# A decoder layer on one core: expert weights prepared one pipeline step later, with the comparison of targets and GpSimd's scaling of weights moved

## The chip, the cores and the metric

The kernel runs on one core of a Trainium2 chip. The metric is the device time of one execution in microseconds (us); the runs below are repeated executions of the same program. The core has five engines with a queue each: TensorE (PE, with its weight loads as PEld), VectorE (DVE), ScalarE (ACT), GpSimd (POOL) and SyncE (SP, which only starts transfers). An engine takes its instructions in the order in which they were written; engines wait for each other by semaphores.

## The reference, cut to what matters

One decoder layer in float32 over x of 8 sequences (B) x 256 tokens (T) x 256 features (D):

```python
x = layernorm(x + linear_attention(x))           # 16 heads, 64 random features each
x = layernorm(x + cross_attention(x, context))   # rotary, 77 context rows per sequence
x = layernorm(x + ffn(x, index_b, index_t))

def ffn(x, index_b, index_t):
    shared = LN(silu(x @ w1 + b1) * (x @ w2 + b2)) @ w3 + b3
    xm = x[index_b, index_t]                     # 512 chosen tokens
    score, e = top1(sigmoid(expert_gate(xm)) + bias)
    ws, we = softmax([sigmoid(shared_gate(xm)), score])
    h = silu(xm @ ew1[e] + eb1[e]) * (xm @ ew2[e] + eb2[e])
    expert = LN(h, g[e], b[e]) @ ew3[e].T + eb3[e]   # 8 experts, hidden width 128
    return shared.at[index_b, index_t].set(shared[index_b, index_t] * ws + expert * we)
```

## The kernel before, in words

The eight sequences run through a software pipeline of three stages. Stage A does the projections and random features of linear attention; stage B its output projection, the first layer norm, and the queries and scores of cross-attention; stage C the rest of cross-attention, the second norm, the shared feed-forward and the third norm. `step(a, b, c)` writes out, for each engine, stage A of sequence a, B of b and C of c, interleaved by hand. There are ten steps, numbered 0 to 9 by the sequence that stage A takes in. Step 1 (a is 1) is the one that the code calls `second`. Step 8 is `step(None, 7, 6)`, the last but one, without stage A; step 9 is `step(None, None, 7)`, the last. After step 9 each engine runs the expert stage, `stage_d`.

TensorE's share of a step is the function `step` in the block `tensor` (from L562), with helpers such as `queries_T` (L503), `scores` (L532), `probs_T` (L542), `weigh_values` (L551), `rows_times` (L498), `hidden` (L511), `gated_T` (L518) and `shared_out` (L524). VectorE's is at L1112: `gate` (L1055), the score maxima and subtractions (L975, L980), `sum_3` (L1023, its sum at L1030), `normalize` (L1076) and `norm_b` (L1002). ScalarE's is at L848, GpSimd's at L1285 with `rstd` (L1235) and the bias sums (L1241). GpSimd's share of a step runs late: it does the sums of norms that VectorE computes one step further on, so that what stands at the end of its step 1 runs in the middle of step 2 of the others.

The expert stage needs prepared weights. Eight expert output matrices w3 (128 x 256 each) are scaled by the norm's gains on GpSimd into `w3g` (`prep_gpsimd`, L1465, one product of 128 x 2048 at L1469, at the end of GpSimd's step 1). TensorE multiplies them by a centering matrix, two experts into one PSUM bank at a time: four pairs (L1492). It also forms constant rows c3 from the norm's offsets with eight small matmuls and one for the biases (L1498, L1500). ScalarE copies each pair into `w3c` and the constants into `c3` (`prep_scalar`, L1502). Before the change all this stands in step 8, spread over TensorE's queue between the projections of stages B and C; the five pieces use banks 2, 6, 2, 0 and 4 and are chained to ScalarE's copies by the counters p_mm and p_out.

Which of the 512 chosen tokens is written last decides where results go. A matmul spreads all targets over the partitions (`spread_targets`, L1544). VectorE compares them with each partition's own target (`prep_same`, L1548, four instructions of 128 x 512 at L1552), GpSimd masks the result (`prep_rows`, L1474, L1478) and VectorE reduces it (`prep_targets`, L1555). The comparison reads bank 1, which `weigh_values(c, 2)` of step 9 overwrites, so TensorE waits there for it. GpSimd gathers the 512 chosen rows of x2 from memory (`gather_rows`, L1567) once the last x2 is stored (SP, L343), and TensorE's part of the expert stage (`tensor`, L1624) begins by transposing them (L1632).

The line that orders the expert stage behind this work is

```python
pe.wait_ge(self.gather, 16 * MT)
pe.wait_ge(self.p_out, self.PREP + 1)
```

Of the kernel before, what the change touches and what calls it, by code (L numbers as in the profile page):

```python
# [114 lines left out]
def decoder_layer(nc, g, out):  # L115
    ctx = ExitStack()
    with ctx:
# [155 lines left out]
        def steps(eng, step):  # L273
# [4 lines left out]
            with eng.Fori(3, B) as i:  # L278
# [11 lines left out]
                     (bank(2), bank(6), bank(2), bank(0), bank(4)), bank(1))  # L290
# [75 lines left out]
        def _(pe):  # L366
# [195 lines left out]
            def step(a, b, c):  # L562
# [23 lines left out]
                if Cc:  # L586
                    if not Bb:
                        pe.wait_ge(D_.p_out, 4)
                    probs_T(c, 2)
# [44 lines left out]
                if Bb and not A:  # L634
                    D_.prep_tensor(pe, 0)
                if A:
                    if Bb:
                        after(pe, y1_sum, 1, b, 1)
                    norms_T(a)
                if Cc:  # L640
                    if not Bb:
                        after(pe, stz_s, TT, c - 1, TT)
                    after(pe, o_b, 2, c, 2)
                    transpose_rows(obT_bank, ob).then_inc(obT_mm, 1)
# [13 lines left out]
                if Bb and not A:  # L658
                    after(pe, y1_sum, 1, b, 1)
                    D_.prep_tensor(pe, 1)  # L660
# [20 lines left out]
                if Bb and not A:  # L681
                    pe.wait_ge(D_.p_out, 1)
                    D_.prep_tensor(pe, 2)
# [23 lines left out]
                if A:  # L707
                    kv(a, 1)
# [28 lines left out]
                if Bb:  # L737
                    after(pe, s_sub, 4, b, 2)
                    scores(b, 2)
# [36 lines left out]
        def _(act):  # L776
# [71 lines left out]
            def step(a, b, c):  # L848
# [31 lines left out]
                if A:  # L880
                    kq_copy(a, 0, k_bank, k_mm, k_out)
                    kq_square(a, 1, q_bank, q_mm, q_out)
                    kq_copy(a, 1, q_bank, q_mm, q_out)
                    after(act, nT_mm, 1, a, 1)
                    after(act, n_mm, 1, a - 1, 1)
                    cp(halfnT[:], nT_bank[:, 0:P]).then_inc(nT_out, 1)
                if Cc:
# [5 lines left out]
                if Bb:  # L893
                    after(act, xq_mm, 1, b - 1, 1)
                    after(act, x1T_mm, 1, b, 1)
                    cp(x1T[:].rearrange("p t c q -> p (t c q)"), x1T_bank).then_inc(x1T_out, 1)
                if A:
# [3 lines left out]
                if A:  # L901
                    f_epsilon(a, 0)
                if Bb and not A:
                    D_.prep_scalar(act, 1)
                if A:
                    place_keys_values(a)
                    f_exponent(a, 1)
                if Bb and not A:
                    D_.prep_scalar(act, 2)
                if A:  # L910
                    f_epsilon(a, 1)
                if Bb and not A:
                    D_.prep_scalar(act, 3)
# [6 lines left out]
                if Bb and not A:  # L920
                    D_.prep_scalar(act, 4)
# [21 lines left out]
        def _(dve):  # L943
# [168 lines left out]
            def step(a, b, c):  # L1112
# [67 lines left out]
                if A:  # L1180
                    f_maximum(a, 3)
                if Cc:
# [12 lines left out]
                if Bb:  # L1195
                    s_maximum(b, 3)
                    s_subtract(b, 3)
# [8 lines left out]
                if Bb and not A:  # L1206
                    D_.prep_same(dve)
# [24 lines left out]
        def _(pool):  # L1232
# [52 lines left out]
            def step(a, b, c):  # L1285
# [49 lines left out]
class stage_d:  # L1335
# [7 lines left out]
    def __init__(self, nc, sb, spare, sem, g, x2_dram, out, banks, ones, minus_half, cst, rows,  # L1343
# [5 lines left out]
        self.y3_sum, self.ft_out, self.y3_dram, self.y3_stored = y3_sum, ft_out, y3_dram, y3_stored  # L1349
        self.prep_banks = prep_banks  # L1350
# [64 lines left out]
        self.g_w3, self.p_mm, self.p_out = n("g_w3"), n("p_mm"), n("p_out")  # L1415
# [49 lines left out]
    def prep_gpsimd(self, pool):  # L1465
# [15 lines left out]
    def prep_bank(self, k):  # L1481
        return self.prep_banks[k]

    PREP = (NU + 1) // 2
    def prep_tensor(self, pe, k):
        mm = self.nc.tensor.matmul
        if k == 0:
            pe.wait_ge(self.g_w3, 4)
        if k < self.PREP:

            for j, n in enumerate(range(2 * k, min(2 * k + 2, NU))):
                last = mm(self.prep_bank(k)[:, j * D:(j + 1) * D], self.cst[:, C_CTR:C_CTR + P], self.w3g[:, n, :], start=True, stop=True)  # L1492
            last.then_inc(self.p_mm, 1)
            return

        o, part = self.prep_bank(self.PREP)[0:NU, 0:D], 3
        for n in range(part * (k - self.PREP), min(part * (k - self.PREP + 1), NU)):
            mm(o, self.lnb_diag[:, n, :], self.w3[:, n, :], start=n == 0, stop=False)  # L1498
        if k == self.PREP + 2:
            mm(o, self.ident[0:NU, 0:NU], self.b3[:], start=False, stop=True).then_inc(self.p_mm, 1)  # L1500

    def prep_scalar(self, act, k):  # L1502
        act.wait_ge(self.p_mm, k + 1)
        if k < self.PREP:
            u = min(2, NU - 2 * k)
            self.nc.scalar.activation(self.w3c[:, 2 * k:2 * k + u, :].rearrange("p u d -> p (u d)"),
                                      self.prep_bank(k)[:, 0:u * D], ACT.Copy).then_inc(self.p_out, 1)
        else:
            self.nc.scalar.activation(self.c3[:], self.prep_bank(k)[0:NU, 0:D], ACT.Copy).then_inc(self.p_out, 1)
# [114 lines left out]
    def tensor(self, pe):  # L1624
# [4 lines left out]
        pe.wait_ge(self.p_out, self.PREP + 1)  # L1629
# [279 lines left out]
```

## Time and profile before

| | |
|---|---|
| runs, us | 449.86, 451.28, 450.02 (median 450.02) |
| the profiled execution, us | 449.27 |
| its span, first to last instruction, us | 447.5 |
| mean granted TensorE clock of the span | 0.951 |
| PE busy / DVE / ACT / POOL, us of the span | 403.7 / 315.6 / 177.7 / 111.4 |

The profile is one execution, somewhat faster than the median. Times of rows are microseconds from the start of its span. The granted clock is the share of TensorE's full speed that the chip let it have in a stretch: 1.00 is 2.4 GHz and 0.50 is 1.2 GHz. A matmul in float32 shows as two rows, so "x4" at L1492 is a pair of matmuls.

### The profile page before, as it was taken

Reading aid. Unit: us, or ns where it says so; the run is one execution under the profiler, and the core shown is the slowest. Engines: PE = TensorE matmul, PEld = TensorE weight load, DVE = VectorE, ACT = ScalarE, POOL = GpSimd, SP = SyncE. Lnnn points to the kernel's source line nnn. Section 1 sums busy time; section 2 is a strip of 40 time slices with the busy share of each in tenths; the row PEclk is TensorE's granted clock in tenths of the full one; section 3 lists DMA queues with packets and bytes.
Section 4 is the critical chain, followed back from the end, with each engine's and each line's share of the span. In section 5 each row is a group of like instructions: output and inputs, shape, how many; then the busy total and the mean of one; then the engine's idle time right before and its main releaser. Section 6 shows DMA issues by size and latency. Waiting matters only on the chain. (4 is left out here: it accounts for less than half of the span.)

```text
span 447.5 us, 8130 instructions
## 1 busy us (share of the span) xinstructions
PE 403.7 (90%) x2636; PEld 314.0 (70%) x2636; DVE 315.6 (71%) x708; ACT 177.7 (40%) x279; POOL 111.4 (25%) x169
## 2 busy tenths in 40 slices
PE   5899998997999999999999999999999656999980
PEld 4578676976888797788879778886975544555650
DVE  2752497489679967967996796799765923367783
ACT  1622246345535644553564455356333201221210
POOL 3023102006312030331203033120320425342225
PEclk9999999999999999999999999999999955899975
DMA  8901010002012101201200120110100102411000
GB/s 293 353 21 26 6 48 1 1 7 72 2 49 47 33 24 27 73 0 49 52 24 28 24 73 0 49 29 0 48 7 26 48 23 70 97 46 47 23 1 24
DMA packets 26193, 20.95 MB, mean 47 GB/s; under 512 B 13298, under 2 KB 22010, under 8 KB 26043
## 3 DMA queue, kind: packets, MB, share of 16 engines
q1 hardware_dynamic: 24872, 17.83, 13.5%
q0 software_dynamic: 576, 1.31, 1.3%
q10 hardware_dynamic: 722, 1.53, 0.9%
q8 instruction: 11, 0.18, 0.2%
q14 instruction: 12, 0.09, 0.1%
HBM read 13.48 MB, written 6.82 MB: 45 GB/s over the span
## 5 line engine op out<-in xcount | busy, mean ns | idle before, releaser
L793 ACT ACTIVATE phi<-phi 128x1024 f32<-128x1024 f32 x32 | 33.8, 1055 | 34.6 <-DVE phi L969 34.6
L949 DVE TENSOR_REDUCE fmax<-psum 128x16 f32<-128x1024 f32 x32 | 39.0, 1217 | 9.7 <-PE psum L368 9.7
L368 PEld LDWEIGHTS psum<-vbd,prT 128*128 128x128 f32 x320 | 38.4, 191 | 4.5 <-issue 2.1
L1237 POOL TENSOR_SCALAR rs<-mv 128x2 f32<-128x2 f32 x24 | 4.6, 192 | 143.8 <-issue 100.3
L368 PE MATMUL psum<-vbd,prT 128*128 128x68 f32 (+1 forms) x320 | 39.7, 275 | 0.5 <-DVE phi L1552 0.5
L969 DVE TENSOR_TENSOR phi<-psum,shift 128x1024 f32<-128x1024 f32 x32 | 39.1, 1222 | 0.8
L368 PE MATMUL psum<-xT,weights 128*128 128x256 f32 x128 | 33.5, 410 | 5.1 <-DMA xT<-in_xT 5.1
L368 PE MATMUL psum<-projbd,qk 64*128 64x256 f32 x256 | 34.4, 396 | 0.5 <-ACT va L778 0.5
L368 PEld LDWEIGHTS psum<-xT,weights 128*128 128x128 f32 x128 | 25.8, 207 | 9.0 <-issue 5.1
L1644 PE MATMUL psum<-sq,w 128*128 128x512 f32 x64 | 30.8, 626 | 0.7 <-ACT sq L1692 0.7
L778 ACT ACTIVATE prT<-psum 128x512 f32<-128x512 f32 x40 | 22.9, 602 | 19.9 <-PE psum L548 19.7
L978 DVE TENSOR_REDUCE smax<-psum 128x8 f32<-128x616 f32 x32 | 25.4, 793 | 6.8 <-PE psum L368 6.0
L368 PE MATMUL psum<-kvbd,phiqT 128*128 128x96 f32 x256 | 29.7, 274 | 0.0
L368 PEld LDWEIGHTS psum<-kvbd,phiqT 128*128 128x128 f32 x256 | 29.2, 192 | 0.0
L368 PEld LDWEIGHTS psum<-projbd,qk 64*128 64x128 f32 x256 | 22.6, 186 | 9.2 <-issue 6.5
L983 DVE TENSOR_TENSOR pr<-psum,smax 128x616 f32<-128x616 f32 x32 | 25.6, 800 | 2.9
L368 PE MATMUL psum<-ktbd,qT 64*128 64x308 f32 x128 | 24.7, 468 | 2.8 <-DVE phi L969 2.4
L548 PE MATMUL psum<-cst,pr 128*128 128x128 f32 x160 | 22.1, 277 | 3.6 <-ACT pr L802 2.6
L783 ACT ACTIVATE sq<-psum 128x512 f32<-128x512 f32 x16 | 9.5, 594 | 39.4 <-PE psum L368 39.4
L802 ACT ACTIVATE pr<-pr 128x616 f32<-128x616 f32 x32 | 22.8, 712 | 5.8 <-DVE pr L983 5.8
L548 PEld LDWEIGHTS psum<-cst,pr 128*128 128x128 f32 x160 | 17.5, 142 | 9.9 <-DVE z L1058 4.7
L812 ACT ACTIVATE phiqT<-psum 128x1024 f32<-128x1024 f32 x16 | 16.4, 1027 | 18.3 <-PE psum L480 18.3
(186 smaller groups left out, 804.4 us busy)
## 6 DMA issues: line engine op xcount, KB each, us to landing
xT<-in_xT SPq DMA_DIRECT2D x8, 256.0 KB, 2.7
xrow<-in_x SPq DMA_DIRECT2D x8, 256.0 KB, 2.8
w<-in_w_units SPq DMA_DIRECT2D x8, 256.0 KB, 2.7
x_rows<-x SPq DMA_DIRECT2D x8, 256.0 KB, 2.3
y_rows<-y SPq DMA_DIRECT2D x8, 256.0 KB, 2.1
out<-x SPq DMA_DIRECT2D x8, 256.0 KB, 2.1
w_units<-in_w_units SPq DMA_DIRECT2D x1, 1024.0 KB
cst<-in_cst ACTq DMA_DIRECT2D x1, 845.0 KB, 6.8
```

Source lines behind the costliest of these rows:

```text
L368: return nc.tensor.matmul(o, l, r, start=start, stop=stop)
L548: last = nc.tensor.transpose(p_banks[g][:, j * P:(j + 1) * P], pr[:, n // KC, n % KC * P:(n % KC + 1) * P], ident)
L778: return nc.scalar.activation(o, i, ACT.Copy, scale=s)
L783: nc.scalar.activation(sq[:, which].rearrange("p c t -> p (c t)"), bank, ACT.Square, scale=SCALE).then_inc(done, 1)
L793: nc.scalar.activation(f, f, ACT.Exp).then_inc(f_exp, 1)
L802: nc.scalar.activation(pr[:, u, 0:HALF], pr[:, u, 0:HALF], ACT.Exp, scale=SCALE).then_inc(s_exp, 1)
L812: nc.scalar.activation(phiqT[:, t].rearrange("p q t -> p (q t)"), ft_banks[t][:], ACT.Copy, bias=EPS_PHI).then_inc(ft_out, 1)
L949: nc.vector.tensor_reduce(fmax[:, u, :], f_banks[u][:].rearrange("p (h m) -> p h m", m=M), AX_X, ALU.max).then_inc(f_max, 1)
L969: tt(phi[:, u // 2, u % 2, :].rearrange("p (h m) -> p h m", m=M), f_banks[u][:].rearrange("p (h m) -> p h m", m=M), shift[:, u, :].unsquee ...
L978: nc.vector.tensor_reduce(smax[:, u, :].rearrange("p (s j) -> p s j", s=2), banks(s_banks[u][:]), AX_X, ALU.max).then_inc(s_max, 1)
L983: tt(pr[:, u, 0:HALF].rearrange("p (s j k) -> p s j k", s=2, k=LK), banks(s_banks[u][:]), smax[:, u, :].rearrange("p (s j) -> p s j", s=2) ...
L1644: last = mm(H_[k][:, r * NM:(r + 1) * NM], self.w12[k][:, r, c, :], self.xgT[:, c, :], start=c == 0, stop=c == DC - 1)
```

## The change

All four pairs and the constants leave step 8 and go into step 9 (`not A and not Bb`). On TensorE, pairs 0 and 1 stand after `weigh_values(c, 3)`, pair 2 before the output projection of cross-attention, the constants behind that projection, pair 3 after `hidden`. ScalarE places pairs 0 to 2 and the constants; VectorE places pair 3. The banks become 2, 6, 6, 2 and 6. `prep_same` moves up in VectorE's step 8, from behind the last scores to just before `gate`. GpSimd's `prep_gpsimd` moves from the end of its step 1 to before `block_keys`, with the large product as its last instruction. The matmuls, copies and products are the same in number and size.

```diff
-                     (bank(2), bank(6), bank(2), bank(0), bank(4)), bank(1))
+                     (bank(2), bank(6), bank(6), bank(2), bank(6)), bank(1))
...
@@ tensor, step @@
-                    if not Bb:
-                        pe.wait_ge(D_.p_out, 4)
                     probs_T(c, 2)
...
-                if Bb and not A:
-                    D_.prep_tensor(pe, 0)
+                if not A and not Bb:
+                    after(pe, y3_sum, TT, c - 1, TT)
+                    D_.prep_pair(pe, 0)
                 if A:
                     if Bb:
                         after(pe, y1_sum, 1, b, 1)
                     norms_T(a)
+                if not A and not Bb:
+                    D_.prep_pair(pe, 1)
...
-                if Bb and not A:
-                    after(pe, y1_sum, 1, b, 1)
-                    D_.prep_tensor(pe, 1)
+                if not A and not Bb:
+                    pe.wait_ge(D_.p_act, 2)
+                    D_.prep_pair(pe, 2)
                 if Cc:
                     after(pe, obT_out, 1, c, 1)
                     rows_times(wx_bank, obT, w["xo"]).then_inc(wx_mm, 1)
...
-                if Bb and not A:
-                    pe.wait_ge(D_.p_out, 1)
-                    D_.prep_tensor(pe, 2)
+                if not A and not Bb:
+                    pe.wait_ge(D_.p_act, 1)
+                    D_.prep_constants(pe)
...
-                if Bb and not A:
-                    D_.prep_tensor(pe, 3)
...
-                        pe.wait_ge(D_.p_out, 2)
+                        after(pe, y1_sum, 1, b, 1)
                     queries_T(b)
...
-                if Bb and not A:
-                    after(pe, rope_m, 3, b, 3)
-                    for k in range(3):
-                        D_.prep_tensor(pe, D_.PREP + k)
...
-                    if not A:
-                        pe.wait_ge(D_.p_out, 3)
                     scores(b, 1)
...
-                        pe.wait_ge(D_.p_out, 5)
+                        after(pe, rope_m, 3, b, 3)
                     probs_T(b, 0)
...
+                if not A and not Bb:
+                    pe.wait_ge(D_.p_act, 3)
+                    D_.prep_pair(pe, 3)
...
-                        after(pe, y3_sum, TT, c - 1, TT)
+                        pe.wait_ge(D_.p_act, 4)
                     shared_out(c)
@@ scalar, step @@
-                    D_.prep_scalar(act, 0)
...
-                    D_.prep_scalar(act, 4)
...
+                    D_.place_pair_scalar(act, 0)
...
+                    D_.place_pair_scalar(act, 1)
                 if Cc:
...
                     cp(obT[:].rearrange("p t c q -> p (t c q)"), obT_bank).then_inc(obT_out, 1)
...
+                    D_.place_pair_scalar(act, 2)
...
                     cp(x2T[:].rearrange("p t c q -> p (t c q)"), x2T_bank).then_inc(x2T_out, 1)
...
+                    D_.place_constants(act)
@@ vector, step @@
                     f_maximum(a, 3)
+                if Bb and not A:
+                    D_.prep_same(dve)
                 if Cc:
                     gate(c)
...
                     s_maximum(b, 3)
+                if not A and not Bb:
+                    D_.place_pair_vector(dve, 3)
...
-                if Bb and not A:
-                    D_.prep_same(dve)
                 if Cc:
                     sum_3(c)
@@ gpsimd, step @@
                     rstd(c, mvz, mvz_s, 4 * EPS_LN, rsz, rsz_s, y3_sum, TT)
+                if second:
+                    pool.wait_ge(pre_pe, 4 + 4)
+                    D_.prep_gpsimd(pool)
                 if A:
                     block_keys(a)
...
-                if second:
-                    pool.wait_ge(pre_pe, 4 + 4 + 2)
-                    D_.prep_gpsimd(pool)
@@ stage_d @@
         gp.memset(self.lnb_diag[:], 0.0).then_inc(self.g_w3, 1)
-        gp.tensor_tensor(self.w3g[:], self.w3[:], self.lng[:].unsqueeze(2).to_broadcast([P, NU, D]), ALU.mult).then_inc(self.g_w3, 1)
...
+        gp.tensor_tensor(self.w3g[:], self.w3[:], self.lng[:].unsqueeze(2).to_broadcast([P, NU, D]), ALU.mult).then_inc(self.g_w3, 1)
...
+    def prep_constants(self, pe):
+        mm, o = self.nc.tensor.matmul, self.prep_banks[3][0:NU, 0:D]
+        for n in range(NU):
+            mm(o, self.lnb_diag[:, n, :], self.w3[:, n, :], start=n == 0, stop=False)
+        mm(o, self.ident[0:NU, 0:NU], self.b3[:], start=False, stop=True).then_inc(self.p_mm, 1)
...
+    def prep_pair(self, pe, k):
         if k == 0:
             pe.wait_ge(self.g_w3, 4)
...
+        for j in range(2):
+            last = self.nc.tensor.matmul(self.prep_banks[k + k // 3][:, j * D:(j + 1) * D], self.cst[:, C_CTR:C_CTR + P],
+                                         self.w3g[:, 2 * k + j, :], start=True, stop=True)
+        last.then_inc(self.p_mm, 1)
...
+    def place_pair_vector(self, dve, k):
+        dve.wait_ge(self.p_mm, 5)
+        to, bank = self.pair(k)
+        self.nc.vector.tensor_copy(to, bank).then_inc(self.p_dve, 1)
...
         pe.wait_ge(self.gather, 16 * MT)
-        pe.wait_ge(self.p_out, self.PREP + 1)
+        pe.wait_ge(self.p_act, 4)
+        pe.wait_ge(self.p_dve, 1)
```

## Rows read from the trace of the kernel before

**Rows 1.** The page: granted TensorE clock in 40 slices of 11.2 us, in tenths.

```profile
PEclk9999999999999999999999999999999955899975
```

**Rows 2.** Windows: length; busy (x) of PE, PEld, DVE, ACT, POOL; granted clock; DMA share, GB/s.

```profile
356.00:358.00 2.00, 1.18 (x5) 0.82 (x5) 2.00 (x4) 0.60 (x1) 0.33 (x1) 0.50 0.37 131
...
383.00:386.00 3.00, 3.00 (x16) 1.89 (x14) 0.00 (x0) 0.88 (x2) 1.42 (x2) 0.96 0.53 101
```

**Rows 3.** Timeline: start, duration (us), engine, line; steps 2 to 4.

```profile
86.94 0.69 DVE L1015 TENSOR_TENSOR y<-psum,xb 128x512 f32<-128x512 f32 x1 [1.06 <-PE psum L368]
...
103.44 3.61 POOL L1469 TENSOR_TENSOR weights<-w_units,lng_units 128x2048 f32<-128x2048 f32 x1
103.68 3.40 DVE L961 TENSOR_TENSOR shift<-fmax,halfn 128x16 f32<-128x16 f32 x1
...
128.29 0.69 DVE L1015 TENSOR_TENSOR y<-psum,xb 128x512 f32<-128x512 f32 x1 [0.56 <-PE psum L368]
...
145.00 0.97 DVE L961 TENSOR_TENSOR shift<-fmax,halfn 128x16 f32<-128x16 f32 x1
...
167.40 0.69 DVE L1015 TENSOR_TENSOR y<-psum,xb 128x512 f32<-128x512 f32 x1 [0.56 <-PE psum L368]
```

**Rows 4.** Timeline of step 1, where GpSimd's product goes.

```profile
51.17 1.69 DVE L1079 TENSOR_SCALAR x<-y,mv,rs 128x256 f32<-128x256 f32 x2 [1.19 <-POOL rs L1239]
...
56.90 0.18 DVE L961 TENSOR_TENSOR shift<-fmax,halfn 128x16 f32<-128x16 f32 x1
...
74.92 1.36 POOL L1249 TENSOR_TENSOR ktbd<-ktr,cst 128x308 f32<-128x308 f32 x2 [22.54 <-PE psum L368]
```

**Rows 5.** Timeline of step 8, the last but one.

```profile
326.75 1.03 PE L1492 MATMUL psum<-weights,cst 128*128 128x256 f32 x4
...
327.62 1.89 PE L368 MATMUL psum<-weights,obT 128*128 128x256 f32 x8
...
334.29 0.69 DVE L1053 TENSOR_TENSOR qT<-psum,rbqT 128x512 f32<-128x512 f32 x1 [0.16 <-PE psum L507]
...
334.83 3.62 PE L1498 MATMUL psum<-w_units,lnb_diag 128*8 128x256 f32 x16
...
338.91 1.31 PE L368 MATMUL psum<-ktbd,qT 64*128 64x308 f32 x8
...
342.12 0.80 DVE L983 TENSOR_TENSOR pr<-psum,smax 128x616 f32<-128x616 f32 x1
...
342.97 0.79 PE L368 MATMUL psum<-ktbd,qT 64*128 64x308 f32 x4
343.05 0.48 DVE L1058 SCALAR_TENSOR_TENSOR z<-psum,cols,h 128x256 f32<-128x256 f32 x1
...
348.24 2.73 DVE L1552 TENSOR_SCALAR phi<-psum,row_to 128x512 f32<-128x512 f32 x4 [0.24 <-issue]
348.42 0.71 POOL L1239 TENSOR_TENSOR rsz<-rsz,minus_half 128x2 f32<-128x2 f32 x1
...
350.88 0.87 DVE L1030 SCALAR_TENSOR_TENSOR y<-psum,rsz,x2c 128x256 f32<-128x256 f32 x2
```

**Rows 6.** Timeline of step 9, the last, and of the expert stage's first matmuls.

```profile
351.02 2.46 PE L368 MATMUL psum<-vbd,prT 128*128 128x136 f32 x20 [0.53 <-DVE phi L1552]
...
355.50 0.42 DVE L1008 TENSOR_TENSOR ob<-psum,denb 128x256 f32<-128x256 f32 x1
...
356.07 1.09 PE L494 MATMUL psum<-cst,ob 128*128 128x128 f32 x4 [2.58 <-DVE ob L1008]
...
357.90 3.78 PE L368 MATMUL psum<-weights,obT 128*128 128x256 f32 x8 [0.75 <-ACT obT L778]
...
365.51 0.37 SPq L343 DMA_DIRECT2D x_rows<-x  x1
...
373.63 1.91 PE L368 MATMUL psum<-w3c_s,z 128*128 128x256 f32 x4
...
376.92 1.97 PE L1632 MATMUL psum<-cst,pr 128*128 128x128 f32 x8 [1.38 <-DMA pr<-x_rows,src_row]
```

More of the change, by code:

```diff
@@ L702, in step @@
                     kv(a, 0)
-                if Bb and not A:
-                    after(pe, rope_m, 3, b, 3)
-                    for k in range(3):
-                        D_.prep_tensor(pe, D_.PREP + k)
-                if A:
                     kv(a, 1)
@@ L883, in step @@
                     kq_copy(a, 1, q_bank, q_mm, q_out)
+                if not A and not Bb:
+                    D_.place_pair_scalar(act, 0)
+                if A:
                     after(act, nT_mm, 1, a, 1)
@@ L886, in step @@
                     cp(halfnT[:], nT_bank[:, 0:P]).then_inc(nT_out, 1)
+                if not A and not Bb:
+                    D_.place_pair_scalar(act, 1)
                 if Cc:
@@ L896, in step @@
                     cp(x1T[:].rearrange("p t c q -> p (t c q)"), x1T_bank).then_inc(x1T_out, 1)
+                if not A and not Bb:
+                    D_.place_pair_scalar(act, 2)
                 if A:
                     f_exponent(a, 0)
-                if Bb and not A:
-                    D_.prep_scalar(act, 0)
-                if A:
                     f_epsilon(a, 0)
-                if Bb and not A:
-                    D_.prep_scalar(act, 1)
-                if A:
                     place_keys_values(a)
                     f_exponent(a, 1)
-                if Bb and not A:
-                    D_.prep_scalar(act, 2)
-                if A:
                     f_epsilon(a, 1)
-                if Bb and not A:
-                    D_.prep_scalar(act, 3)
                 if Cc:
@@ L919, in step @@
                     f_exponent(a, 2)
-                if Bb and not A:
-                    D_.prep_scalar(act, 4)
+                if not A and not Bb:
+                    D_.place_constants(act)
                 if A:
@@ L1196, in step @@
                     s_maximum(b, 3)
+                if not A and not Bb:
+                    D_.place_pair_vector(dve, 3)
+                if Bb:
                     s_subtract(b, 3)
@@ L1205, in step @@
                     norm_a(a, 0)
-                if Bb and not A:
-                    D_.prep_same(dve)
                 if Cc:
@@ L1414, in __init__ @@
         self.loaded, self.w12_loaded = n("loaded"), [n("w12_loaded_even"), n("w12_loaded_odd")]
-        self.g_w3, self.p_mm, self.p_out = n("g_w3"), n("p_mm"), n("p_out")
+        self.g_w3, self.p_mm, self.p_act, self.p_dve = n("g_w3"), n("p_mm"), n("p_act"), n("p_dve")
         self.ix_loaded, self.ix, self.keep, self.scatter = n("index_loaded"), n("index"), n("keep"), n("scatter")
@@ L1479, in prep_rows @@
                                          base=j * P, pattern=[[-1, NM]], channel_multiplier=1).then_inc(self.keep, 1)
[L1481 to L1486, printed above, removed]
+    def prep_constants(self, pe):
[3 more added lines that the diff above has]
+        mm(o, self.ident[0:NU, 0:NU], self.b3[:], start=False, stop=True).then_inc(self.p_mm, 1)
@@ L1487, in prep_tensor @@
+    def prep_pair(self, pe, k):
         if k == 0:
             pe.wait_ge(self.g_w3, 4)
[L1489 to L1498, printed above, removed]
@@ L1499, in prep_tensor @@
-        if k == self.PREP + 2:
-            mm(o, self.ident[0:NU, 0:NU], self.b3[:], start=False, stop=True).then_inc(self.p_mm, 1)
-    def prep_scalar(self, act, k):
-        act.wait_ge(self.p_mm, k + 1)
[L1504 to L1509, printed above, removed]
+        for j in range(2):
+            last = self.nc.tensor.matmul(self.prep_banks[k + k // 3][:, j * D:(j + 1) * D], self.cst[:, C_CTR:C_CTR + P],
+                                         self.w3g[:, 2 * k + j, :], start=True, stop=True)
@@ new lines, in prep_pair, with place_constants, pair, place_pair_scalar @@
+        last.then_inc(self.p_mm, 1)
+    def place_constants(self, act):
+        act.wait_ge(self.p_mm, 4)
+        self.nc.scalar.activation(self.c3[:], self.prep_banks[3][0:NU, 0:D], ACT.Copy).then_inc(self.p_act, 1)
+    def pair(self, k):
+        return self.w3c[:, 2 * k:2 * k + 2, :].rearrange("p u d -> p (u d)"), self.prep_banks[k + k // 3]
+    def place_pair_scalar(self, act, k):
+        act.wait_ge(self.p_mm, k + 1)
+        to, bank = self.pair(k)
+        self.nc.scalar.activation(to, bank, ACT.Copy).then_inc(self.p_act, 1)
@@ L1511, in index_link @@
+    def place_pair_vector(self, dve, k):
+        dve.wait_ge(self.p_mm, 5)
+        to, bank = self.pair(k)
+        self.nc.vector.tensor_copy(to, bank).then_inc(self.p_dve, 1)
     def index_link(self, dve, ins, event):
```

## Prediction, made before the result was known

> **What bounds the kernel now.** I read the page's row of granted clock first, then the timeline, because the change touches three short stretches and the mean over 447.5 us says nothing about them. TensorE's clock stands near full up to the last step of the pipeline, is at half through the last step and the start of the expert stage, and then comes back [rows 1, 2]. In the seven full steps the period is 39.11 us, but step 2 takes 41.35 (L1015, 86.94 to 128.29, against 128.29 to 167.40): 2.24 us too much [rows 3]. In that step GpSimd's product L1469 runs from 103.44 for 3.61 us, and VectorE's tiny L961, which starts at 103.68, takes 3.40 us. The same instruction takes 0.97 in step 3, where it meets only a bias sum [rows 3].
>
> In step 8 the preparation stands in TensorE's queue ahead of the scores: L1498 and its successor hold it from 334.83 until the scores start at 338.91, though their queries are ready at 334.98 (L1053, 334.29 plus 0.69) [rows 5]. In step 9 TensorE has nothing from 353.48 until 356.07; the four transposes then take 1.09 us, and the eight matmuls of the output projection 3.78 us, where the same eight took 1.89 in step 8 [rows 5, 6]. From the store of x2 at 365.51 the gathers lead to L1632 at 376.92, and all that follows hangs on that [rows 6].
>
> **GpSimd's product, moved to step 1.** It leaves step 2, whose L961 then meets only the bias sum, as in step 3. L961 alone gives 3.40 less 0.97, 2.43; the period gives 2.24. I take 2.2, as the period holds what other engines absorbed. The new place is behind a bias sum of step 1 that makes VectorE's L1079 last until 52.86 (51.17 plus 1.69). GpSimd's next instruction now starts only at 74.92 after 22.54 us of idleness, so nothing in its queue is late [rows 4]. Started at 52.86, 3.61 us end at 56.47, before the next L961 at 56.90; three tiny instructions go ahead of it, in those 0.43 us. Bounds: nothing, or the 3.2 that L961 lost in step 2 (3.40 less the 0.18 that it takes undisturbed). I take nothing, since L961 at 56.90 is the nearest row. The Trainium skill ("SBUF — State Buffer", "Who interferes with whom") says that the engine that comes first keeps the shared port for its whole instruction, so that a VectorE instruction with two SBUF inputs waits out a GpSimd instruction that reads SBUF. By that page the cost would be just the time by which the product runs past 56.90, so some tenths at most; no row shows the new place. The preparation issues no DMA, and no queue of SP changes.
>
> **Step 8, TensorE.** The pair at 326.75 goes, so the projection moves from 327.62 to about 326.8: 0.8. The two pairs before the queries stand beside VectorE's rotation; I count 0.1. Queries are then ready at 334.1 and, without the constants, the scores start at 334.15: **4.75 earlier** [rows 5]. The copies on ScalarE go from step 8 too; nothing waits for them but those matmuls, so they count nothing.
>
> **Step 8, VectorE.** The comparison L1552, 2.73 us, now comes right after L983 of the second scores (end 342.92, new 338.17). So L1058 starts at 340.95 in place of 343.05: 2.1 earlier, and with it the rest up to the statistics and GpSimd's L1239 (end 349.13, new 347.05). The sum L1030 then no longer sits behind the comparison: it starts at 347.1, not 350.88, **3.78 earlier** [rows 5]. The same holds for the last attention output, L1008: end 352.14 instead of 355.92. TensorE's last weighing, now ending at 353.48, moves by 2.1 and by the 0.53 that it waited for L1552, to 350.85, and is no bound [rows 6]. What is queued behind the comparison is L1058, and TensorE waits for that: a new pause of about 2.5 us (2.73 and 0.48 less the 0.79 of the scores between) [rows 5].
>
> **Step 9.** Two pairs, 1.03 each [rows 5], follow the weighing: to 352.95, so the transposes start 0.7 after they could. TensorE then hardly stops between 350 and 361, so I take full clock: transposes 0.6, ScalarE's copy and hand-over 0.74 (357.16 to 357.90), 0.4 for the third pair, which ends after that copy, then 1.89 for the projection: it ends at 356.6, not 361.68 (357.90 plus 3.78) [rows 5, 6]. That is **5.1**: 3.8 from step 8, and 1.3 of clock less what the pairs cost. From there to the store of x2 are 3.83 us of VectorE and GpSimd, unchanged. The constants (4.1 us) lie beside these 3.83; the 0.3 left over, the fourth pair and the copies delay only the shared feed-forward, which ends some 4 us before the gathered rows land. If the clock were at half, they would need 8.2: that is the third rival. Store to L1632, 11.41 us, is unchanged [rows 6].
>
> **Sum.** 2.2 and 5.1 are 7.3. The profiled execution took 449.27 us (span 447.5 and 1.8 around it), so 442.0; the median of the runs, 450.02, is 0.75 above it, so **442.7**.
>
> **The rivals.** *The pause takes the clock.* After 2.58 us without work the transposes ran at half clock, and the stretch from 356 to 358 has a granted 0.50, which is 1.2 of 2.4 GHz [rows 2, 6]. The new pause in step 8 is as long. Half clock lasted 6.3 us from L1632 on (376.92 to about 383.2, by the 0.96 in 383 to 386) [rows 2, 6]; 6.3 us at half cost 3.1 of TensorE's work, of which some 0.6 is slack before L1008: 2.5, so 445.2. For it speaks the length, against it that work stands close on both sides and that such pauses need not always fall the same way. The Trainium skill ("TensorE: Matmul & The Clock Gate", "HAM oscillation") says that pauses in TensorE's work throttle it and that the start of the next work pays. [...]
>
> *The product stalls step 1 as it did step 2:* 3.2 back, 445.9. Against it stands the 0.43 us of room [rows 4].
>
> *Slower: the pairs do not hold the clock in step 9.* At half clock the pairs take 4.2 (to 355.05), transposes, hand-over and third pair lead to 358.3, the projection ends at 362.1, later than now. The constants then need 8.2 against 3.83 and hold up the shared feed-forward, whose last matmuls now end at 375.54 (373.63 plus 1.91), 13.86 after the projection: 362.1, 13.86, 4.4 and 0.2 for the fourth pair are 380.6. TensorE itself, not the gather, would then release L1632, 3.7 late; less 2.2 that is 1.5 slower, 451.5 [rows 6]. It decides from the point where this queue ends after the gathered rows land. Against it: TensorE has work without a pause there, and such work brought the clock back in 6.3 us.
>
> **How the numbers follow.** Forecast 0.58, the clock falls in the pause 0.27, the stall in step 1 0.07, slower 0.04, gains that cancel to nothing 0.04. A measurement can tell about 0.3%, 1.35 us, from no change. All but the last two are faster by more: 0.92; the same 0.04; slower 0.04. The range: the runs differ by 1.4 (449.86 to 451.28), and a shorter half-clock stretch at L1632 could give up to 2 more, so 440.2; upward it takes in both faster rivals, 446.2.
>
> **What would show it.** Right: L961 of step 2 near 0.97 and L1015 at 39.1 apart; scores of step 8 starting right after L1053; L1030 no longer behind L1552; the projection of step 9 in 1.89, not 3.78; the store of x2 near 358, L1632 near 369.6. A granted clock under 1.00 in step 8 means the first rival; L961 of step 1 over 0.18 the second; 3.78 for the projection the third. The forecast is wrong if the store of x2 moves by less than 5 us.

## The result, and the profile after

The changed kernel takes 442.62 us, median of 4 runs (441.73 to 443.89), beside 450.65 for the kernel before (4 runs): a ratio of 0.983, interval 0.980 to 0.986. A second set, with the experiments, gave 442.87 (6 runs, 442.65 to 444.52), ratio 0.982 (0.979 to 0.986). The forecast was 442.7.

The profiled execution of the first set took 443.47 us (span 441.6); below it is "the profile after". The page's row of granted clock answers to [rows 1]: of the 558 in the last step and at the start of the expert stage (slices 33 to 35) a 9, a 6 and an 8 are left, but two 8s are new, in slices 7 and 31. The 5 of the last slice stands in both.

```profile
PEclk9999998999999999999999999999998996899985
```

Windows of the profile after; columns as in [rows 2]. The stretch from 356 to 358, 0.50 before, is at full clock; step 1 (70 to 74) and step 8 (334 to 337) are now at half, and the start of the expert stage (370 to 377) still is.

```profile
70.00:72.00 2.00, 1.15 (x6) 1.18 (x7) 1.97 (x3) 0.73 (x2) 0.00 (x0) 0.71 0.00 0
72.00:74.00 2.00, 2.00 (x10) 1.67 (x10) 0.80 (x2) 1.50 (x3) 0.00 (x0) 0.50 0.00 0
...
334.00:337.00 3.00, 3.00 (x11) 1.78 (x8) 2.15 (x3) 0.58 (x2) 0.00 (x0) 0.50 0.29 92
...
356.00:358.00 2.00, 2.00 (x11) 0.86 (x10) 0.94 (x4) 0.00 (x0) 0.81 (x2) 1.00 0.00 0
...
370.00:377.00 7.00, 6.20 (x13) 3.40 (x14) 1.09 (x5) 1.20 (x2) 4.72 (x6) 0.50 0.40 118
```

Timeline of the profile after. Lines went from the code above these, so L961 is now L952, L1015 is L1006, L1058 is L1049, L1030 is L1021, L1552 is L1548, L1632 is L1629. The first seven rows answer to [rows 3, 4], the others to [rows 5, 6].

```profile
52.95 3.60 POOL L1467 TENSOR_TENSOR weights<-w_units,lng_units 128x2048 f32<-128x2048 f32 x1
...
56.88 0.18 DVE L952 TENSOR_TENSOR shift<-fmax,halfn 128x16 f32<-128x16 f32 x1
...
70.85 1.09 PE L548 MATMUL psum<-cst,pr 128*128 128x128 f32 x4 [2.06 <-ACT pr L797]
...
88.54 0.69 DVE L1006 TENSOR_TENSOR y<-psum,xb 128x512 f32<-128x512 f32 x1 [1.06 <-PE psum L368]
...
105.28 0.97 DVE L952 TENSOR_TENSOR shift<-fmax,halfn 128x16 f32<-128x16 f32 x1
...
127.49 0.69 DVE L1006 TENSOR_TENSOR y<-psum,xb 128x512 f32<-128x512 f32 x1 [0.56 <-PE psum L368]
...
166.59 0.69 DVE L1006 TENSOR_TENSOR y<-psum,xb 128x512 f32<-128x512 f32 x1 [0.55 <-PE psum L368]
...
332.09 0.63 PE L507 MATMUL psum<-cst,qr 128*128 128x128 f32 x4 [1.53 <-DVE qr L1039]
...
333.50 2.30 PE L368 MATMUL psum<-ktbd,qT 64*128 64x308 f32 x8
...
340.54 0.47 DVE L1049 SCALAR_TENSOR_TENSOR z<-psum,cols,h 128x256 f32<-128x256 f32 x1
...
341.07 0.66 PE L548 MATMUL psum<-cst,pr 128*128 128x128 f32 x4 [1.53 <-DVE z L1049]
...
346.46 0.88 DVE L1021 SCALAR_TENSOR_TENSOR y<-psum,rsz,x2c 128x256 f32<-128x256 f32 x2 [1.22 <-POOL rsz L1233]
...
351.65 0.63 PE L494 MATMUL psum<-cst,ob 128*128 128x128 f32 x4
...
353.27 1.89 PE L368 MATMUL psum<-weights,obT 128*128 128x256 f32 x8
355.09 3.62 PE L1479 MATMUL psum<-w_units,lnb_diag 128*8 128x256 f32 x16
...
358.98 0.37 SPq L343 DMA_DIRECT2D x_rows<-x  x1
...
370.11 1.97 PE L1629 MATMUL psum<-cst,pr 128*128 128x128 f32 x8 [4.34 <-DMA pr<-x_rows,src_row]
...
372.77 6.31 PE L1641 MATMUL psum<-sq,w 128*128 128x512 f32 x8 [0.69 <-ACT sq L1689]
```

**How to read them.** Walk from anchor to anchor. Step 2 lasts 38.95 us (88.54 to 127.49) instead of 41.35: 2.40 gained. But step 1 ended at 88.54, not at 86.94: 1.60 lost, because TensorE waited 2.06 us for the probabilities and came out of the wait at half clock. The same wait stands in the profile before, and there the clock held: the four matmuls behind it took 0.63 us, here 1.09. So the rest of the pipeline runs 0.8 ahead. From the sum that ends step 2 to the transposes of the rotated queries in step 8 (L507) are 204.60 us, 205.36 before: the pair that left. From L507 to the store of x2 (L343) are 26.89 us; before, 31.86. The store is 6.5 us earlier, the gathered rows' first matmuls 6.8 (370.11 against 376.92), and the end of the span 5.9: the first matmuls of the expert stage run at half clock for longer than before.

Three rows of the timeline before that go with these and with the experiments: the wait of step 1, the wait in step 2 that GpSimd's product caused on TensorE, and L507 of step 8.

```profile
70.86 0.63 PE L548 MATMUL psum<-cst,pr 128*128 128x128 f32 x4 [2.06 <-ACT pr L802]
...
108.39 0.79 PE L368 MATMUL psum<-ktbd,qT 64*128 64x308 f32 x4 [2.39 <-DVE phi L969]
...
333.65 0.60 PE L507 MATMUL psum<-cst,qr 128*128 128x128 f32 x4
```

### The profile page after: what moved, and what is told of

It is laid out like the page before. It is cut to its first block, busy times and chain, and to the rows that moved or that the text cites. A ratio compares the mean times of both kernels' runs of the same rounds, so it can differ in the third digit from the quotient of the medians.

```text
span 441.6 us, 8130 instructions
## 1 busy us (share of the span) xinstructions
PE 400.9 (91%) x2636; PEld 312.2 (71%) x2636; DVE 313.8 (71%) x709; ACT 177.4 (40%) x278; POOL 111.3 (25%) x169
## 3 DMA queue, kind: packets, MB, share of 16 engines
q0 software_dynamic: 576, 1.31, 1.2%
q10 hardware_dynamic: 722, 1.53, 1.0%
## 4 chain that ended last, share of the span: by engine, by line
PE 74%; DVE 10%; issue 8%; ACT 4%; DMA 2%; POOL 1%; DVEq 0%; SPq 0%; ACTq 0%; POOLq 0%
PE psum L368 51%; PE psum L1641 6%; PE psum L548 4%; PE psum L494 3%; DVE smax L969 3%; PE psum L1667 2%; PE psum L480 2%; ACT qk L773 1%; PE psum L507 1%; ACT phi L788 1%; DVE pr L1794 1%; DMA weights<-in_w_aq 1%; DMA pr<-x_rows,src_row 1%; PE psum L1479 1%; POOL out L1612 1%
## 5 line engine op out<-in xcount | busy, mean ns | idle before, releaser
L368 PE MATMUL psum<-xT,weights 128*128 128x256 f32 x128 | 32.4, 400 | 5.6 <-DMA weights<-in_w_aq 5.6
L548 PE MATMUL psum<-cst,pr 128*128 128x128 f32 x160 | 22.8, 281 | 4.5 <-DVE z L1049 2.3
L368 PE MATMUL psum<-ktbd,qT 64*128 64x308 f32 x128 | 26.0, 490 | 0.4
L548 PEld LDWEIGHTS psum<-cst,pr 128*128 128x128 f32 x160 | 17.8, 144 | 11.1 <-DVE z L1049 5.7
```

The lines of the kernel that those rows point to most:

```text
L368: return nc.tensor.matmul(o, l, r, start=start, stop=stop)
L548: last = nc.tensor.transpose(p_banks[g][:, j * P:(j + 1) * P], pr[:, n // KC, n % KC * P:(n % KC + 1) * P], ident)
```

## The experiments

Theory: the moves act by the steps of the prediction, and TensorE's pauses take a part back through the clock. Rival: the clock has no part in it, and the rest comes from the comparison's place on VectorE or from the order of the queues. Each move was first made or undone alone, then the pauses were filled one by one.

**1. The product alone** (kernel before, with this edit).

```diff
+                if second:
+                    pool.wait_ge(pre_pe, 4 + 4)
+                    D_.prep_gpsimd(pool)
                 if A:
                     block_keys(a)
...
-                if second:
-                    pool.wait_ge(pre_pe, 4 + 4 + 2)
-                    D_.prep_gpsimd(pool)
...
-        gp.tensor_tensor(self.w3g[:], ...)
...
+        gp.tensor_tensor(self.w3g[:], ...)
```

> The kernel before with GpSimd's product alone moved to step 1. Theory (the parts add up): L961 of step 2 falls from 3.40 to about 0.97 us, the step takes 39.0 instead of 41.35, and the time is 2.2 to 2.4 us under that of before. Rival (the product stalls VectorE in step 1 instead, or the stall was hidden): no change, with a stretched small sum in step 1.

Measured: 447.54 us against 450.32, ratio 0.992 (0.989 to 0.994): 2.8 us. The timeline of this kernel, the product and VectorE's L961 of steps 1 and 2:

```profile
52.30 3.60 POOL L1472 TENSOR_TENSOR weights<-w_units,lng_units 128x2048 f32<-128x2048 f32 x1
...
56.24 0.18 DVE L961 TENSOR_TENSOR shift<-fmax,halfn 128x16 f32<-128x16 f32 x1
...
104.60 0.97 DVE L961 TENSOR_TENSOR shift<-fmax,halfn 128x16 f32<-128x16 f32 x1
```

The product ends at 55.90, before L961 starts, which takes its 0.18: no stall in the new place. Step 2 lasts 38.95 (L1015 at 87.86 and 126.81). In this profile the clock fell in step 1 (0.50 from 72 to 74), which ended 0.92 later than before. The 0.4 above the forecast's 2.4 would fit with what the next run shows; that they come from it isn't shown.

**2. The comparison alone** (kernel before, with this edit).

```diff
                     f_maximum(a, 3)
+                if Bb and not A:
+                    D_.prep_same(dve)
                 if Cc:
                     gate(c)
...
-                if Bb and not A:
-                    D_.prep_same(dve)
                 if Cc:
                     sum_3(c)
```

> The kernel before with VectorE's comparison alone moved up in step 8. Theory (a later scores chain, only paid for because the constants left): the gate starts 2.7 us later, the sum behind it saves 1.7 at the old place, so about 1.0 us slower than before. Rival (the new place is worth something by itself, since TensorE no longer waits 0.53 us for it): 0.5 to 1.7 us faster.

Measured: 452.65 us (10 runs, 451.3 to 454.21), ratio 1.004 (1.002 to 1.007): 2.3 slower, not 1. The timeline has two waits of TensorE, one in step 2 and one in step 8:

```profile
107.63 1.40 PE L368 MATMUL psum<-ktbd,qT 64*128 64x308 f32 x4 [2.38 <-DVE phi L969]
...
348.24 0.66 PE L548 MATMUL psum<-cst,pr 128*128 128x128 f32 x4 [2.24 <-DVE z L1058]
```

and the windows behind the first show half clock (1.2 of 2.4 GHz):

```profile
108.00:110.00 2.00, 2.00 (x7) 1.00 (x6) 1.93 (x4) 1.87 (x3) 0.00 (x0) 0.50 0.40 99
```

The second wait is the comparison's; the clock fell behind it too (0.50 from 350 to 352), and from L507 to the store are 32.85 us, 0.99 more than before, as expected. The first is the old wait behind GpSimd's product. It was as long in the profile before (2.39), but there the clock held; here it fell, and step 2 lasted 44.36 us (86.19 to 130.55) instead of 41.35. So the product in step 2 costs 2.4 us, and in this profile 3.0 more, since the wait took the clock. The account of this execution closes: 0.99 and 3.01, less the 0.75 by which its step 1 ended earlier (86.19 against 86.94), are 3.25, and it took 452.53 us, 3.26 more than the profile before (449.27). In how many executions the wait takes the clock is not known; that this is also why moving the product alone gave more than 2.4 is likely, not shown.

**3. The constants back in step 8** (changed kernel; the later waits and the bank renumbered to match).

```diff
-                if not A and not Bb:
-                    pe.wait_ge(D_.p_act, 1)
-                    D_.prep_constants(pe)
...
+                if Bb and not A:
+                    after(pe, rope_m, 3, b, 3)
+                    pe.wait_ge(D_.g_w3, 4)
+                    D_.prep_constants(pe)
                 if Bb:
                     scores(b, 0)
```

> The changed kernel with the constants alone back in step 8, ahead of the first scores. Theory (they stood in the way of the scores): 4 us slower than the changed kernel, so about 3.7 to 4.2 us under before. Rival (VectorE's chain hides them, the gain is TensorE's clock in step 9): less than 1 us slower than the changed kernel.

Measured: 446.34 us, ratio 0.989 (0.984 to 0.993), so 3.5 to 3.7 slower than the changed kernel. The timeline shows the constants between the rotated queries and their scores again:

```profile
331.19 3.62 PE L1480 MATMUL psum<-w_units,lnb_diag 128*8 128x256 f32 x16
...
335.27 1.31 PE L368 MATMUL psum<-ktbd,qT 64*128 64x308 f32 x8
```

The scores start 5.28 us after L507 (329.99), 1.41 in both profiles of the changed kernel. Of the moves undone alone this one carries most.

**4. The pairs stay in step 8, the constants go** (kernel before, with this edit and the two other moves; a bank and the later waits to match).

```diff
+                if not A and not Bb:
+                    after(pe, y3_sum, TT, c - 1, TT)
+                    for k in range(3):
+                        D_.prep_tensor(pe, D_.PREP + k)
...
-                if Bb and not A:
-                    after(pe, rope_m, 3, b, 3)
-                    for k in range(3):
-                        D_.prep_tensor(pe, D_.PREP + k)
```

> The changed kernel with the four pairs left in step 8 and only the constants in step 9. Theory (the pairs hold TensorE's clock in step 9): the pause of some 2 us before the transposes of step 9 comes back, the projection after it takes 3.78 us instead of 1.89, the scores start 0.9 later; 2.5 to 3 us slower than the changed kernel. Rival (the clock would have held without them): the projection takes 1.89, and the kernel is 0.3 to 0.9 us slower than the changed one.

Measured: 444.80 us, ratio 0.987 (0.981 to 0.993), about 2 us slower than the changed kernel. Its timeline and its windows: without pairs in front of it, the projection of step 9 runs at half clock.

```profile
352.90 3.66 PE L368 MATMUL psum<-weights,obT 128*128 128x256 f32 x8 [0.74 <-ACT obT L778]
```

```profile
352.00:354.00 2.00, 1.25 (x5) 0.92 (x4) 1.93 (x5) 0.60 (x1) 0.00 (x0) 0.72 0.02 6
354.00:356.00 2.00, 2.00 (x6) 1.60 (x5) 0.15 (x1) 0.00 (x0) 0.00 (x0) 0.50 0.00 0
```

1.77 us lost on these eight matmuls (3.66 against 1.89). The pause before the transposes was 0.90 us here, not the 2 that I had expected, and the clock still fell in front of the projection. The net worth of the pairs' place is smaller, since step 9 is rid of their own time: from L507 to the store are 29.92 us (330.47 to 360.39), 29.30 in run 5, where the clock fell in the same place of step 8.

**5. The changed kernel again**, on the same chip as the next three.

> The changed kernel once more, beside the three that differ from it by one thing. Theory: 442 to 443 us, in two groups some 1.7 us apart, as the runs of both kernels have been so far, by whether TensorE's clock falls in a pause of step 1 (2.06 us).

Measured: 442.87 us, as above. But its profile is another one (span 441.1): step 1 and the gap before the rotated queries keep the clock, and the pause behind the comparison takes it. Windows, then timeline:

```profile
336.00:338.00 2.00, 0.06 (x2) 0.00 (x0) 2.00 (x4) 0.43 (x1) 0.00 (x0) 1.00 0.00 0
338.00:340.00 2.00, 1.71 (x9) 1.08 (x10) 1.93 (x4) 0.60 (x1) 0.00 (x0) 0.87 0.00 0
340.00:346.00 6.00, 6.00 (x26) 5.53 (x26) 3.94 (x11) 2.08 (x4) 2.15 (x3) 0.50 0.00 1
```

```profile
329.79 0.63 PE L507 MATMUL psum<-cst,qr 128*128 128x128 f32 x4 [1.54 <-DVE qr L1039]
331.20 1.31 PE L368 MATMUL psum<-ktbd,qT 64*128 64x308 f32 x8
...
337.76 0.48 DVE L1049 SCALAR_TENSOR_TENSOR z<-psum,cols,h 128x256 f32<-128x256 f32 x1
...
338.29 0.66 PE L548 MATMUL psum<-cst,pr 128*128 128x128 f32 x4 [2.24 <-DVE z L1049]
...
359.09 0.37 SPq L343 DMA_DIRECT2D x_rows<-x  x1
```

From L507 to the store are 29.30 us here, 26.89 in the profile after: the half clock from 340 to 346 is dearer than the one of 334 to 337. The other profile lost 1.6 in step 1 instead, and the stores lie 0.11 apart.

**6. The comparison back at its old place** (changed kernel; the edit of run 2 undone).

> The changed kernel with the comparison back at its old place in VectorE's step 8. Theory (its new place costs 2.7 us before the gate and saves 1.7 before the sum): 0.5 to 1.0 us faster than the changed kernel, with the pause of 1.5 us in TensorE before the second probabilities gone. Rival (TensorE's last weighings and the sum wait for it): 0.5 to 1.7 us slower.

Measured: 440.44 us (6 runs, 438.95 to 443.33), ratio 0.976 (0.972 to 0.981): 2.4 below run 5, though one of its runs lies inside that one's spread. Windows and timeline:

```profile
332.00:334.00 2.00, 2.00 (x8) 1.03 (x8) 0.72 (x1) 0.49 (x1) 0.36 (x1) 0.51 0.19 50
```

```profile
330.52 0.63 PE L507 MATMUL psum<-cst,qr 128*128 128x128 f32 x4 [1.53 <-DVE qr L1039]
331.93 2.34 PE L368 MATMUL psum<-ktbd,qT 64*128 64x308 f32 x8
...
345.65 2.46 PE L368 MATMUL psum<-vbd,prT 128*128 128x136 f32 x20 [0.53 <-DVE phi L1548]
...
357.89 0.37 SPq L343 DMA_DIRECT2D x_rows<-x  x1
```

Here the clock fell in the gap before L507, as in the profile after. With the fall in the same place the new place of the comparison is the better one by 0.5 us (26.89 against 27.37 from L507 to the store; the old one makes the weighing wait 0.53 for the comparison). So by these profiles its cost is less VectorE's time than the pause of 2.24 us that it makes on TensorE, and the clock that goes with it. I had expected 0.5 to 1 us and no pause; one of 0.95 is left (the table below).

**7. A pair in the gap before the rotated queries** (changed kernel; ScalarE's copy of it moved along).

```diff
-                if not A and not Bb:
-                    after(pe, y3_sum, TT, c - 1, TT)
-                    D_.prep_pair(pe, 0)
...
                     D_.spread_targets(pe)
+                    after(pe, y1_sum, 1, b, 1)
+                    D_.prep_pair(pe, 0)
```

> The changed kernel with pair 0 in step 8 again, but in the pause that TensorE makes there while VectorE rotates the queries. Theory (that pause takes the clock in the profiled run of the changed kernel, so that the scores take 2.30 us and not 1.31): the clock stays at 1.00 from 333 to 337, the time is up to 0.9 us shorter. Rival (the pause costs nothing, the pair delays the queries): 0 to 0.5 us slower.

Measured: 443.29 us (6 runs, 442.31 to 444.55), ratio 0.983 (0.979 to 0.987): no gain. The gap is now 0.67 and the scores take 1.31, but the pause behind the comparison takes the clock, as in run 5: the four matmuls of L548 behind it take 1.11 us, 0.63 at full clock.

```profile
328.74 1.03 PE L1487 MATMUL psum<-weights,cst 128*128 128x256 f32 x4
...
338.94 1.11 PE L548 MATMUL psum<-cst,pr 128*128 128x128 f32 x4 [2.24 <-DVE z L1050]
```

**8. Work ahead of the gathered rows** (changed kernel, in `stage_d`; four matmuls of 512 columns that nobody reads).

```diff
+        for _ in range(4):
+            mm(self.PX[:, 0:NM], self.ident, self.w3[:, 0:2, :]..., start=True, stop=True)
         pe.wait_ge(self.gather, 16 * MT)
```

> The changed kernel with four idle matmuls of 512 columns, whose result nobody reads, while TensorE waits for the gathered rows. Theory (the half clock after this wait costs TensorE's time on the path): the clock stays at 1.00, the transposes take about 1.05 us instead of 1.97 and the first hidden layer 3.6 instead of 6.31; 2.5 to 3.6 us faster than the changed kernel. Rival (the clock falls in another stretch or the idle matmuls outlast the gather): no change, or some tenths slower.

Measured: 439.98 us (6 runs, 439.19 to 441.59), ratio 0.976 (0.972 to 0.979): 2.9 below run 5, and the spreads don't meet. The timeline, the added work first:

```profile
365.78 3.60 PE L1625 MATMUL psum<-w_units,cst 128*128 128x512 f32 x8
370.28 1.09 PE L1631 MATMUL psum<-cst,pr 128*128 128x128 f32 x8 [0.91 <-DMA pr<-x_rows,src_row]
372.11 3.70 PE L1643 MATMUL psum<-sq,w 128*128 128x512 f32 x8 [0.74 <-ACT sq L1691]
```

1.09 and 3.70 where run 5 had 1.97 and 5.86. The work ends at 369.38, 0.90 before the transposes of the rows start, so it holds nothing up.

**9. Work in step 1** (changed kernel; two matmuls that nobody reads ahead of the wait of 2.06 us).

```diff
                     scores(b, 1)
+                if second:
+                    pe.wait_ge(pre_dve, 13)
+                    for _ in range(2):
+                        mm(bank(5)[:, 0:512], ident, qk[:, 0]...)
```

> The changed kernel with two matmuls of 512 columns, whose result nobody reads, in step 1 behind the second block's scores, where TensorE waits 2.06 us for ScalarE's probabilities in the changed kernel's profile. There the granted clock fell to 0.50 for about 4 us and L1006 ended step 1 at 88.54 us, 1.6 later than in the profile before (86.94), where it did not fall. If the pause takes the clock in a part of the executions: step 1 ends at 86.9 to 87.3 in the profile, the clock from 68 to 76 us stays at 1.00, the time is 0.4 to 1.2 us below the changed kernel's 442.9, and its runs lie closer together. If the fall has another cause, the time is the same or, by the two matmuls, up to 0.5 us longer.

Measured: 442.42 us (5 runs, 442.36 to 443.52), ratio 0.983 (0.981 to 0.985). The profile has step 1 at 1.00 and its end at 87.15, and four of five runs lie within 0.2 us, as theory has it. But 0.45 us below run 5, on another chip, is inside the interval, and step 1 kept the clock in most kernels without this work too. Not shown.

**10 to 12. Edits together:** all four of runs 6 to 9; the same without the pair in the gap; runs 6 and 8 alone.

> Four edits in one: the comparison of targets back at its old place, the first pair's preparation in step 8's gap before the rotated queries, four matmuls without a reader ahead of the wait for the gathered rows, two in step 1 behind the second block's scores. Alone these measured -2.4 us (comparison back), +0.4 (pair in the gap) and -2.9 (matmuls ahead of the gathered rows). If the pair in the gap holds the clock there and the pause before the probabilities, now shorter by the comparison, doesn't take it either: 442.9 - 2.4 - 2.9 - 0.5 to 1.5, so 436 to 437.1 us. If the clock still falls once in step 8: 437.5 to 439.

> The same without the pair in the gap: comparison back, matmuls ahead of the gathered rows, two in step 1. If the parts add up: 442.9 - 2.4 - 2.9 - 0.5 = 437.1, within 1 us. If the pair in the gap is what is needed to keep the clock in step 8, this one is 1 to 2 us slower than the one with all four; if it isn't, the two are the same within 0.5 us.

> The comparison of targets back and the four matmuls ahead of the gathered rows, nothing in step 1. The gains lie in different steps, one ahead of the store of x2 and one behind the gather, so if both hold they add: 442.9 - 2.4 - 2.9 = 437.6 us, within 1. If the gain of the comparison was only a shift of where the clock falls (from step 8 to the tail), the sum falls short: 439 to 440. Against the kernel with matmuls in step 1 too, this one should be 0.4 to 1.2 slower if step 1's pause takes the clock in a part of the executions.

Measured: 436.73 us (ratio 0.971, 0.969 to 0.973), **436.63** (0.970, 0.968 to 0.972) and 437.89 (0.971, 0.969 to 0.974), beside 450.07. The parts add up (437.1, 437.1 and 437.6 expected for the case that they do), and the second is the fastest kernel here, 6.2 us below the changed one. The pair in the gap brought nothing beside the rest. The third has two groups of runs, three at 437.9 to 438.5 and two at 436.4; its profile is of the upper group, and in it the clock fell in the gap before L507 (27.38 us from there to the store, against 25.76 in the two others, where it fell nowhere in step 8). Step 1 was at 1.00 in all three, so these runs say nothing about its two matmuls. The fastest one's L507, gate and store:

```profile
330.01 0.63 PE L507 MATMUL psum<-cst,qr 128*128 128x128 f32 x4 [1.54 <-DVE qr L1043]
...
335.56 0.48 DVE L1053 SCALAR_TENSOR_TENSOR z<-psum,cols,h 128x256 f32<-128x256 f32 x1
...
355.77 0.37 SPq L343 DMA_DIRECT2D x_rows<-x  x1
```

**What step 8 costs, by where the clock fell.** One profile of each kernel, in us:

| kernel | wait before L507 | wait before second L548 | clock fell | L507 to store |
|---|---|---|---|---|
| changed, first set | 1.53 | 1.53 | gap before L507 | 26.89 |
| changed, run 5 | 1.54 | 2.24 | behind the comparison | 29.30 |
| work ahead of gather | 1.54 | 2.24 | behind the comparison | 29.29 |
| work in step 1 | 1.54 | 2.24 | behind the comparison | 27.78 |
| pair in the gap | 0.67 | 2.24 | behind the comparison | 28.40 |
| comparison back | 1.53 | 0.95 | gap before L507 | 27.37 |
| runs 6 and 8 together | 1.54 | 0.96 | gap before L507 | 27.38 |
| the fastest | 1.54 | 0.52 | nowhere | 25.76 |
| all four | 0.68 | 0.52 | nowhere | 25.76 |

With the comparison at its new place the clock fell once in every profile; with it at the old one, in two of four. A fall in the gap costs 1.6 us (27.38 less 25.76). A fall behind the comparison costs up to 2.4 more than one in the gap (29.30 less 26.89). That a fall belongs to the pause just ahead of it is read from its place, as the granted clock drops up to 1.8 us after that pause has ended. For the pause behind the comparison the experiments bear it out: where it was 0.52 to 0.96 us in place of 2.24, the clock held behind it in all four profiles, though in two of these it had fallen just before, in the gap. For the gap before L507 they don't: the clock held there with the pair in it (0.67 and 0.68 us), but in five profiles without it too.

## Why the prediction was right, point by point

**GpSimd's product, 2.2.** Right: 2.40 in step 2, and nothing in step 1 (L952 at 56.88 takes 0.18). The rival of a stall in step 1 fell. By the Trainium skill ("SBUF — State Buffer", "Who interferes with whom") only an overlap with L952 could have made it wait, and the trace agrees: the product ends at 56.55, 0.33 before L952. What the prediction left out is the pause of 2.4 us that the old place put into TensorE's step 2, which took the clock in one of the two profiles that have it (run 2).

**Step 8, TensorE, 4.75.** Right: L507 0.76 earlier for the pair, and the scores 1.41 after it instead of 5.26. Missed: the two pairs that "stand beside VectorE's rotation", counted as 0.1, were TensorE's work in that wait. Without them there is a gap of 1.53 us, which took the clock in three of eight profiles.

**Step 8, VectorE, 2.1 and 3.78.** Right in run 5, where the clock held up to the gate: from L507 it comes after 7.97 us (337.76 less 329.79) instead of 9.40 (343.05 less 333.65), 1.43 and the pair's 0.76 earlier: 2.2. In the profile after, with half clock in between, the sum comes 14.37 us after L507 (346.46 less 332.09) instead of 17.23 (350.88 less 333.65), which with 0.76 is 3.6 where the forecast had 3.78. The forecast's pause of 2.5 us came as 2.24. What the forecast did not weigh is the comparison left where it was. The gate is earlier because the constants have left; the comparison's new place takes a part of that back. In the fastest kernel, with the comparison at its old place, the gate comes 5.55 us after L507 (335.56 less 330.01), 2.42 sooner than in run 5, and in both the clock held up to there.

**The clock behind that pause.** This is where the working was wrong. The forecast took the clock as held there ("such pauses need not always fall the same way") and gave the first rival 0.27. Seven profiles have this pause at 2.24 us: four in the table and those of runs 2, 3 and 4. The clock fell behind it in all seven. It held only in the profile after, where it had fallen 7 us earlier and the pause was 1.53. The Trainium skill ("TensorE: Matmul & The Clock Gate", "HAM oscillation") says that the work behind a pause pays, but of pauses longer than this one; here 2.24 us were followed by half clock each time, and the measurement decides. By the forecast's own sign ("A granted clock under 1.00 in step 8 means the first rival") the rival was the one that came, though in the profile after the fall lay in another pause. Its price, 2.5 us, was near what runs 5 and 6 differ by (2.4). Its time, 445.2, did not come: run 5's profile has the fall and took 442.79. From L507 to the store it was 1.7 longer than forecast, not 2.5 (see below); its step 1 ended 0.74 sooner than in the profile before (86.20 against 86.94); and 0.75 of the 445.2 is what the median lay above the profile.

**Step 9.** Right: transposes 0.63, projection 1.89, 3.82 us from its end (355.16) to the store, with the constants at full clock beside them. That the pairs hold the clock is shown by run 4, in one profile: without them the projection takes 3.66. The rival that ends slower has nothing for it.

**Why the time was met nonetheless.** On the span's own basis the sum was short: 442.0 forecast for a profiled execution, 443.47 and 442.79 measured, 0.8 to 1.5 us more. Two errors go against each other in it. The forecast left out the clock's falls, which cost 1.60 us in step 1 of the profile after. And it was too careful from L507 to the store: 31.86 less 4.3 (the 5.1, without the 0.8 by which L507 moves) gives 27.6, but the profile after took 26.89 there in spite of a fall in the gap; with the fall behind the comparison run 5 took 29.30. The forecast then added 0.75, since the median before lay that far above its profile; the medians after lie 0.85 below theirs and 0.08 above. The gather came a little sooner after the store than the 11.41 assumed (11.13 and 10.92), the expert stage behind it took 0.9 and 0.5 longer. Single steps were right to some tenths; that the total was within 0.2 is luck in good part. The lower end of the range, 440.2, does not follow from its two terms: 442.7 less 1.4 and less 2 is 439.3. The result lies above both.

**What stays open.** Which of several pauses takes the clock in an execution: a wait of 1.53 or 1.54 us took it in three profiles and left it in five, and 2.06 us in step 1 took it in the profile after and in that of run 1, not in run 5. The comparison at its new place with its pause filled by other work was not tried, so no profile shows what that place is worth with the clock held. The single moves, 2.8 (run 1), 3.5 (run 3), 2.0 (run 4) and 2.4 the other way (run 6), add up to 5.9 us; the change is worth 7.3 to 8.0, and the difference is not assigned to any of them.

## What to carry to other kernels

Work that is moved off a queue leaves a pause there: look at what it was covering, and price the pause by the granted clock of the work behind it, not by its length alone. Where TensorE is known to wait for a transfer, work without a reader just ahead of that wait can be worth more than it costs: here 2.9 us for 3.6 us of matmuls that fit into idle time. One profile shows one way in which an execution can go, so take two before a pause is called harmless.

## What was not expected of the hardware

- A pause of one length takes TensorE's clock in one execution and not in the next: 2.39 us in step 2 left it at 1.00 before, 2.38 us took it to 0.50 in run 2, for 3.0 us of time.
- The granted clock stayed at 1.00 from 356 to 358 us of the profile after, while TensorE ran the constants' matmuls, which have 8 output partitions.
- No profile in the table has more than one fall in step 8: where the gap before L507 took the clock, the slower work behind it shortened the next pause (1.53 or 0.95 us), and behind that one the clock held.
